# First layer's attention: value products of two steps issued together, maxima over pairs of PSUM banks, scores in three single banks

## What was changed

Three things change in `attend`, which also loses its branches for the causal layer (they were not taken in the first layer). The maximum products of two heads fill a tile of two banks, and one DVE reduction takes 128x1024 to two maxima; there are two such tiles, where there were three single banks, and the two transposes use the same two tiles. The scores go to three single banks, each with its own exponential of 128x512. The value products of steps n-2 and n-1 are issued together at the end of steps with even `kb`; steps with odd `kb` have none.

```diff
-    BANKS = 3
-    TURN = GH
+    SIDES, PAIRS = 2, 2
+    BANKS, S_BANKS = 2, 3
+    TURN = PAIRS
...
-        ps_s = psum(f"d{l}_ps_s", 4)
-        ps_m = [psum(f"d{l}_ps_m{i}") for i in range(BANKS)]
+        ps_s = [psum(f"d0_ps_s{i}") for i in range(S_BANKS)]
+        ps_m = [psum(f"d0_ps_m{i}", PAIRS) for i in range(BANKS)]
...
             # ACT
-                    for pair in range(2):
+                    for h in range(GH):
                         if inside(n, STEPS):
-                            act.wait_ge(s_mm, 2 * n + pair + 1)
+                            number, r, _ = s_item(b, offset, h)
+                            act.wait_ge(s_mm, number + 1)
                             wait(act, pv, n - PROBS + 1)
-                            act.activation(
-                                probs[:, offset % PROBS, 2 * pair:2 * pair + 2, 0:wide],
-                                pair_scores(kb, pair),
-                                ACT.Exp, scale=L.scale).then_inc(exps, 1)
-                        if pair == 0 and kb == LAG and inside(u - 1, UNITS):
+                            act.activation(probs[:, offset % PROBS, h, :], ps_s[r][:, :], ACT.Exp, scale=L.scale
+                                           ).then_inc(exps, 1)
+                        if h == 1 and kb == LAG and inside(u - 1, UNITS):
...
             # DVE
-                                dve.tensor_reduce(maxima[:, h, qb:qb + 1], ps_m[r][:, :], AX.X, ALU.max
-                                                  ).then_inc(drained, 1)
+                            dve.tensor_reduce(maxima[:, SIDES * pair:SIDES * (pair + 1), qb],
+                                              ps_m[r][:, :].rearrange("p (h n) -> p h n", h=SIDES),
+                                              AX.X, ALU.max).then_inc(drained, 1)
...
             # PE
-                    wait(pe, exps, exps_before(kb, n, pair))
-                    for i in range(2):
-                        h = 2 * pair + i
-                        ...
-                    mm.then_inc(s_mm, 1)
+                    for side in range(SIDES):
+                        number, r, free = s_item(b, offset, SIDES * pair + side)
+                        wait(pe, exps, free)
+                        h = SIDES * pair + side
+                        pe.matmul(ps_s[r][:, :], k[g][0:M_ROW + 2, h, kb * P:(kb + 1) * P], q[g][0:M_ROW + 2, h, :],
+                                  start=True, stop=True).then_inc(s_mm, 1)
...
-                    bank = next_bank(b, offset, h)
-                    mm = pe.matmul(bank[:, 0:wide], q[g][0:M_ROW, h, qb * P:(qb + 1) * P],
-                                   k[g][0:M_ROW, h, 0:wide], start=True, stop=True)
+                    banks = next_bank(b, offset, pair)
+                    for side in range(SIDES):
+                        h = SIDES * pair + side
+                        mm = pe.matmul(banks[:, side * SEQ:(side + 1) * SEQ],
+                                       q[g][0:M_ROW, h, qb * P:(qb + 1) * P], k[g][0:M_ROW, h, :],
+                                       start=True, stop=True)
                     mm.then_inc(filled, 1)
...
                     scores(b, offset, 0)
                     for_maxima(b, offset, 0)
                     scores(b, offset, 1)
                     for_maxima(b, offset, 1)
-                    for_maxima(b, offset, 2)
-                    with_v(b, offset - LAG)
-                    for_maxima(b, offset, 3)
+                    if kb % 2 == 0:
+                        with_v(b, offset - 2)
+                        with_v(b, offset - 1)
```

More of the change, by code:

```diff
@@ L1259, in attend @@
 def attend(nc, L, w):
-    l = L.index
     UNITS = BATCH * GROUPS
@@ L1273, in attend @@
     RUNS = [part_runs([pair[i] for pair in L.products]) for i in range(2)]
-    USED = len(L.products) * ROW
-    causal = l == 1
-    LEAD = 2 * TPB if causal else 2 * TPB - 1
-    BANKS = 3
-    TURN = GH
-    TURN_AT, LOAD_AT = (0, 0) if causal else (1, 2)
-    LAG = 2 if causal else 1
+    SIDES, PAIRS = 2, 2
+    LEAD = 2 * TPB - 1
+    BANKS, S_BANKS = 2, 3
+    S_BATCH = PER_BATCH * GH
+    TURN = PAIRS
+    TURN_AT, LOAD_AT, LAG = 1, 2, 1
     PROBS = 4
@@ L1285, in attend @@
         S = lambda name: L.semaphore(f"d_{name}")
[L1286 to L1296, removed]
-        ps_s = psum(f"d{l}_ps_s", 4)
-        ps_m = [psum(f"d{l}_ps_m{i}") for i in range(BANKS)]
-        ps_o = psum(f"d{l}_ps_o")
+        q = [sb(f"d0_q{g}", [P, GH, SEQ], F32R) for g in range(GROUPS)]
+        k = [sb(f"d0_k{g}", [P, GH, SEQ], F32R) for g in range(GROUPS)]
+        v = sb("d0_v", [P, GROUPS, TPB, GH, VC])
+        probs = sb("d0_probs", [P, PROBS, GH, SEQ])
+        maxima = sb("d0_maxima", [P, GH, TPB])
+        m_parts = sb("d0_m_parts", [P, 2, GH, TPB])
+        mT = sb("d0_mT", [2 * GH * TPB, 2, P])
+        o = sb("d0_o", [P, SEQ])
+        inv = sb("d0_inv", [P, 2, TPB, GH])
+        out = sb("d0_out", [P, TPB, P])
+        ps_s = [psum(f"d0_ps_s{i}") for i in range(S_BANKS)]
+        ps_m = [psum(f"d0_ps_m{i}", PAIRS) for i in range(BANKS)]
+        ps_o = psum("d0_ps_o")
         qk_in = [S(f"qk_in{g}") for g in range(GROUPS)]
@@ L1307, in attend @@
         s_mm, exps, pv, o_copied, o_inv = S("s_mm"), S("exps"), S("pv"), S("o_copied"), S("o_inv")
-        minus_one, o_zero, selected = S("minus_one"), S("o_zero"), S("selected")
-        tile_rows = sb(f"d{l}_rows", [P, 2, 2, ROW_W])
-        index = sb(f"d{l}_index", [P, 2, 2], I32)
+        minus_one, o_zero = S("minus_one"), S("o_zero")
+        tile_rows = sb("d0_rows", [P, 2, 2, ROW_W])
+        index = sb("d0_index", [P, 2, 2], I32)
         row_in = [S(f"row_in{i}") for i in range(2)]
@@ L1316, in attend @@
         dispatched = S("dispatched")
-        dispatch_pool, dispatch_act, dispatch_pe, dispatch_dve = dispatch(L, w, sb, ps_m[0], ps_m[1], dispatched)
+        dispatch_pool, dispatch_act, dispatch_pe, dispatch_dve = dispatch(
+            L, w, sb, ps_m[0][:, 0:SEQ], ps_m[1][:, 0:SEQ], dispatched)
         LOADS = len(RUNS[0]) + len(RUNS[1]) + 1
@@ L1342, in attend @@
         for n in range(-LEAD, STEPS + TPB):
-            for h in range(GH):
+            for pair in range(PAIRS):
                 if 0 <= n + LEAD < STEPS:
-                    items[n, h] = len(items)
+                    items[n, pair] = len(items)
             if (n % TPB == TURN_AT and 0 <= n // TPB + 1 < UNITS) or (n % TPB == LAG + 1 and 0 <= n // TPB - 1 < UNITS):
@@ L1357, in item, with s_item @@
             return PER_LOOP * (b - 1) + number, number % BANKS
[L1359 to L1382, removed]
+        def s_item(b, offset, h):
+            nb, g, kb, _, _ = at(b, offset)
+            place = GH * (TPB * g + kb) + h
+            if place >= S_BANKS:
+                free = S_BATCH * nb + place - S_BANKS + 1
+            else:
+                free = S_BATCH * (nb - 1) + max(p for p in range(S_BATCH) if p % S_BANKS == place) + 1
+            return S_BATCH * nb + place, place % S_BANKS, free
         with nc.Block() as block:
@@ L1432, in _ @@
                 for g in range(3):
-                    if USED < M_ROW:
-                        sp.wait_ge(cleared, 2 * (1, 2, GROUPS)[g])
+                    sp.wait_ge(cleared, 2 * (1, 2, GROUPS)[g])
                     load(0, g)
@@ L1442, in _ @@
                 dispatch_pool(pool)
[L1444 to L1447, removed]
+                for g in range(GROUPS):
+                    pool.memset(k[g][0:M_ROW, :, :].bitcast(F32), 0.0).then_inc(cleared, 1)
+                    pool.memset(q[g][0:M_ROW, :, :].bitcast(F32), 0.0).then_inc(cleared, 1)
                 pool.memset(tile_rows[:, :, :, :], 0.0).then_inc(rows_zero, 1)
@@ L1476, in step @@
                 def step(b, offset):
[L1477 to L1484, removed]
+                    nb, g, kb, _, u = at(b, offset)
                     if kb >= TPB - 2 and inside(u, UNITS):
@@ L1497, in step @@
                     _, _, kb, n, u = at(b, offset)
-                    for pair in range(2):
+                    for h in range(GH):
                         if inside(n, STEPS):
-                            act.wait_ge(s_mm, 2 * n + pair + 1)
+                            number, r, _ = s_item(b, offset, h)
+                            act.wait_ge(s_mm, number + 1)
                             wait(act, pv, n - PROBS + 1)
-                            wide = SEQ - first(kb)
-                            act.activation(
-                                probs[:, offset % PROBS, 2 * pair:2 * pair + 2, 0:wide],
-                                pair_scores(kb, pair),
-                                ACT.Exp, scale=L.scale).then_inc(exps, 1)
-                        if pair == 0 and kb == LAG and inside(u - 1, UNITS):
+                            act.activation(probs[:, offset % PROBS, h, :], ps_s[r][:, :], ACT.Exp, scale=L.scale
+                                           ).then_inc(exps, 1)
+                        if h == 1 and kb == LAG and inside(u - 1, UNITS):
```

(40 more changed lines are left out.)

## The program it belongs to

```python
xn = layernorm(x)
q = (xn @ Wq + bq).reshape(16, 512, 16, 8) @ Wp          # per head
k = (xn @ Wk + bk).reshape(16, 512, 16, 8) @ Wp
v = (xn @ Wv + bv).reshape(16, 512, 16, 8)
scores = einsum('bnhi,bmhi->bnhm', q, k) / sqrt(8)
s = einsum('bnhm,bmhe->bnhe', softmax(scores), v)        # L0 attention
x = x + s * silu(moe(xn))
# ... the second layer, with latent causal attention, follows
```

## Where the time went without the edit

| What | Value |
|---|---|
| Time, median of 3 runs (lowest to highest) | 3103.35 us (3100.64 to 3106.88) |
| Profiled execution: its own time / its span | 3101.58 us / 3099.7 us |
| PE busy over the span | 2692.3 us (87%) |
| DVE busy over the span | 1991.1 us (64%) |
| ACT busy over the span | 1378.8 us (44%) |
| L1539, DVE maxima, x1024 | 676.2 us, mean 688 ns |
| L1504, ACT exponentials of 128x1024, x512 | 503.7 us, mean 1022 ns |
| L1612, PE products for the maxima, x1024 | 397.6 us, mean 432 ns |
| L1612, PE weight loads for them, x1024 | 195.9 us, mean 191 ns |
| L1593, PE score products, x1024 | 332.7 us, mean 407 ns |
| L1628, PE value products, x2048 | 267.7 us, mean 594 ns |

### Its profile

How to read it: one execution, slowest core, us unless ns; L and a number is a source line. 1 busy time by engine, 2 the same in 40 slices (tenths; PEclk the granted TensorE clock), 3 DMA queues, 4 the chain that set the end, 5 groups by cost and what they waited for, 6 DMA issues and landing times. The chain is left out here.

```text
span 3099.7 us, 62557 instructions
## 1 busy us (share of the span) xinstructions
PE 2692.3 (87%) x15886; PEld 1845.8 (60%) x15886; DVE 1991.1 (64%) x4849; ACT 1378.8 (44%) x2189; POOL 1117.8 (36%) x1622
## 2 busy tenths in 40 slices
PE   3649999999999779999572899999999997999985
PEld 2424545545545369999561555555555555999974
DVE  2688888888888513221375778888788884333327
ACT  1316666666666512222350455545455554444431
POOL 1031111111111235540012566666666664554100
PEclk9969999999999989999755899999999999999995
DMA  6934444444444376662591777777777774777439
GB/s 221 272 79 72 71 75 70 72 67 74 71 74 71 72 254 213 212 192 71 165 297 47 166 173 168 173 171 173 171 173 167 174 173 129 228 230 225 127 94 281
DMA packets 517053, 465.58 MB, mean 150 GB/s; under 512 B 118416, under 2 KB 376304, under 8 KB 514672
## 3 DMA queue, kind: packets, MB, share of 16 engines
q1 hardware_dynamic: 471120, 396.42, 54.3%
q0 software_dynamic: 20000, 55.68, 5.0%
q10 hardware_dynamic: 25856, 12.59, 1.4%
HBM read 221.14 MB, written 115.41 MB: 109 GB/s over the span
## 5 line engine op out<-in xcount | busy, mean ns | idle before, releaser
L1539 DVE TENSOR_REDUCE d_maxima<-d_ps_m 128x1 f32<-128x512 f32 x1024 | 676.2, 688 | 106.3 <-PE d_ps_m L1612 96.3
L1504 ACT ACTIVATE d_probs<-d_ps_s 128x1024 f32<-128x1024 f32 x512 | 503.7, 1022 | 368.9 <-PE d_ps_s L1593 368.9
L2169 ACT ACTIVATE d_probs<-d_ps_s 128x512 f32<-128x512 f32 (+1 forms) x704 | 371.7, 562 | 412.0 <-PE d_ps_s L2369 404.1
L1612 PE MATMUL d_ps_m<-d_k,d_q 96*128 96x512 f32 x1024 | 397.6, 432 | 19.8 <-DVE d_ps_o L1520 19.3
L1018 PEld LDWEIGHTS c_ps_y<-c_down,c_hT 128*128 128x128 f32 x3328 | 404.7, 192 | 10.9
L1018 PE MATMUL c_ps_y<-c_down,c_hT 128*128 128x128 f32 x3328 | 405.5, 275 | 0.0
L1007 PE MATMUL c_ps_h<-c_xT,c_up 128*128 128x256 f32 x1664 | 399.8, 384 | 0.0
L1042 POOL DMA_INDIRECT routed<-c_y,c_tags x288 | 277.3, 963 | 286.7 <-DVE c_y L1117 213.3
L1472 POOL DMA_INDIRECT slots_in<-d_rows,d_index x128 | 124.0, 969 | 691.0 <-DMA d_rows<-xn 632.0
L1612 PEld LDWEIGHTS d_ps_m<-d_k,d_q 96*128 96x128 f32 x1024 | 195.9, 191 | 275.8 <-DVE d_maxima L1539 220.9
L2369 PE MATMUL d_ps_s<-d_qk 98*128 98x512 f32 (+3 forms) x1024 | 331.8, 376 | 31.0 <-DMA d_qk<-d_mT 30.9
(11 more groups left out here) (292 smaller groups left out, 3494.0 us busy)
## 6 DMA issues: line engine op xcount, KB each, us to landing
d_qk<-d_parts SPq DMA_DIRECT2D x768, 128.0 KB
c_down<-in_down SPq DMA_DIRECT2D x152, 256.0 KB, 2.9
d_x<-d_x_parts SPq DMA_DIRECT2D x192, 128.0 KB, 2.4
c_up<-in_up SPq DMA_DIRECT2D x76, 258.0 KB, 2.7
c_up<-in_up SPq DMA_DIRECT2D x76, 256.0 KB, 2.7
c_rows<-slots_in SPq DMA_DIRECT2D x144, 132.0 KB, 2.6
d_q<-q SPq DMA_DIRECT2D x128, 128.0 KB
d_rows<-xn SPq DMA_DIRECT2D x256, 64.0 KB, 2.4
```

What stands on the lines that cost most here:

```text
L1504: act.activation(probs[:, offset % PROBS, 2 * pair:2 * pair + 2, 0:wide], pair_scores(kb, pair), ACT.Exp, scale=L.scale).then_inc(exps, 1)
L1539: dve.tensor_reduce(maxima[:, h, qb:qb + 1], ps_m[r][:, :], AX.X, ALU.max).then_inc(drained, 1)
L1612: mm = pe.matmul(bank[:, 0:wide], q[g][0:M_ROW, h, qb * P:(qb + 1) * P], k[g][0:M_ROW, h, 0:wide], start=True, stop=True)
L2169: act.activation(probs[kb][:, i * heads:(i + 1) * heads, :], ps_s[r][:, 0:heads * wide].rearrange("p (h n) -> p h n", h=heads), ACT.Exp, s ...
```

## A guess before measuring

VectorE, with only two tiles, was to bound the loop: 2 x 6.25 + 1.45 = 13.95 us a unit, 0.7 to 0.8 more; 64 units give about +45 us, a little less taken. Predicted 3140 us, range 3065 to 3180.

## On the chip

The kernel now needs 1.2% more time.

| | Before | Changed |
|---|---|---|
| Time, median of 4 runs (lowest to highest) | 3102.51 us (3100.64 to 3106.88) | 3140.07 us (3135.01 to 3141.87) |
| Profiled execution: own time / span | 3101.58 / 3099.7 us | 3138.53 / 3136.4 us |
| First to last value product | 228.9 to 1069.4 us | 237.2 to 1108.9 us |
| First to last maximum | 207.0 to 1050.4 us | 210.6 to 1083.1 us |

The ratio of the runs is 1.0116, 95% interval 1.0099 to 1.0134 (the two medians alone give 1.0121): slower. From the start of the first value product to that of the last the stage takes 871.7 us instead of 840.5, 31.2 more.

The account below looks back on a forecast made before the run.

Parts of the forecast that it names:

- a loop from block to block: From one double value block to the next: 6.25 us, longer than TensorE's 5.75 and today's 6.08 for two steps.
- the loop with the transposes of the result: One of a unit's two loops: 6.25 us plus about 0.55 for transposing the result, forecast at 6.80 us.
- the one with the transpose of the maxima: The unit's other loop: 6.25 us plus about 0.9 of waits around that transpose, forecast at 7.15 us.
- the two reductions: VectorE's two paired maxima within the loop, at 1.2 us each: 2.4 us.
- the release of a tile with the weight load behind it: Within the loop, after the two reductions and before TensorE fills the last pair: 0.2 us.
- the transposes of the result: TensorE's transposes of a unit's result, adding about 0.55 us to one of its two loops.
- The last pair with the entry into the block: End of the loop: 0.46 us for filling the last pair and 0.1 for entering the double value block.
- the 45 of the sum: Whole stage: 0.7 to 0.8 us more a unit, over 64 units about +45 us.
- The transpose of the maxima: Takes a tile in the rotation; TensorE stops until the first pair is drained, the next pair waits too: about 0.9 us.
- The gain that TensorE alone should have had: Were TensorE the only limit, a unit would fall by 1.1 us, some 50 to 70 us in all.
- a rival: Reductions keep up, TensorE stays the limit with fewer switches, ending near 3055 us; faster by over 0.2% had chance 0.25.
- The wait for the copy of the result: Value products' wait for that copy, 0.51 us a unit before the change, was to drop out.

## Afterwards

### Why the prediction was right

The main cause of the 1.16% is that the value products of two steps are issued as one block while VectorE has only two tiles of score products to reduce. The block keeps TensorE for 1.83 us, VectorE then idles for 1.0 to 1.1 us in every loop, and TensorE's products later stand idle for reductions, 42.2 us in the whole run against 0.3 before. Issuing the value products step by step again, with all else of the change kept, brought the time to 3094.6 us (0.9979 of before); moving the value products alone, with nothing else of the change, made the kernel before slower (1.0086).

**VectorE's loop sets the end, not TensorE.** The prediction summed a loop from block to block: block, two scores, first pair, two reductions, release, last pair. That held. With the reductions cut from 1.22 to 0.69 us the changed kernel ran in 3083.9 us, 0.9945 of before, while with the exponentials cut from 0.60 to 0.38 us it stayed at 1.0085.

**The sizes of the loops.** Forecast were 6.80 us for the loop with the transposes of the result and 7.15 us for the one with the transpose of the maxima; 6.52 and 7.08 were measured in an ordinary unit. The block was put at 1.85 us and took 1.83, a paired reduction at 1.2 and took 1.22 by itself. Three terms were too large: the two reductions, put at 2.4 us, took 2.31, since four in a row take 4.62; the release of a tile with the weight load behind it, put at 0.2, took about 0.1 (second reduction done at about 710.21 us, next filling at 710.31); and the transposes of the result, put at 0.55, took 0.41 (706.28 to 706.69 us). The last pair with the entry into the block was too small, 0.56 for 0.66. So an ordinary unit took 13.60 us where 13.95 was forecast, against 13.29 from block to block before (the prediction had counted 13.25).

**The total came so near by luck.** Over 64 units this mechanism accounts for some 20 us (0.31 x 64), not for the 45 of the sum, from which the forecast took a little off. The rest of the measured 37.6 us has sources that the prediction did not have: some 9 us of waits for ScalarE where new sequences begin (below; they do not appear with the value products issued step by step), 4.7 us in the run-up ahead of the first value product, and 3.6 us ahead of the stage, where nothing changed.

**The transpose of the maxima.** That it takes a tile in the rotation and holds up TensorE twice was forecast at about 0.9 us a unit. The trace shows 0.46 us ahead of the transpose and 0.59 ahead of the next pair, 1.05 us. This is the larger part of the wait: the other loop is only 0.38 us longer than the 6.14 us that TensorE's own work in it takes (16 products of 0.23, 2.05 for the block, 0.41).

**The gain that TensorE alone should have had.** The prediction put it at 50 to 70 us and let a rival end near 3055 us by it. The gain exists and was slightly over-sized: with both reductions and exponentials cut the kernel took 3056.67 us, 0.9848 of before, about 45 us less. Of the 2.7% between that and the changed kernel, halving the reductions alone brought 1.7%, and halving the exponentials about 0.3% alone but 1.0% once the reductions were halved.

**What the prediction left out.** It put ScalarE at nothing. For an ordinary unit of the changed kernel that held: with the exponentials halved its loops were still 6.53 and 7.08 us. But where a new sequence begins, every fourth unit, the first loop took 7.11 us instead of 6.52. The rotation of the three score banks starts again at bank 0 there, and a sequence has 64 scores, one more than 21 turns of three, so the new sequence's first score goes to the bank that the last one has just filled and waits 0.50 us for its exponential. With the exponentials halved this loop took 6.52 us. The 15 changes of sequence at 0.58 us are some 9 us, about the 0.3% that halving the exponentials brought; no run let the rotation go on across sequences. Behind VectorE, ScalarE is the second limit: with the reductions halved alone the scores' weight loads waited 54 us for exponentials in a stretch of 400 us, and the kernel took 3083.9 us, where with both halved it took 3056.67. So reductions that kept up would not have been enough for the rival's 3055 us.

**The wait for the copy of the result** was forecast to drop out, 0.51 us a unit. It did: the value products show no idle time before them in the changed kernel.

The Trainium skill, in "Perfetto Trace Analysis", section "Optimizing Scalar/DVE Operations", says that grouping into larger operations helps throughput if the engine is saturated, and that an engine that isn't but causes bubbles elsewhere may do better with smaller ones. Here grouping did save busy time (1.22 us for a pair, 1.38 us for two singles), but VectorE was busy 305 of 400 us, not saturated, and made TensorE wait, which is the second case. Smaller reductions alone were no cure, though: with single maxima in three banks the kernel with the double block was still slower than before (1.0086), and an ordinary unit of it took 13.58 us against 13.60 with pairs.

### What to carry to other kernels

Before gathering an engine's work into longer blocks, add up the loop of the engine that it feeds: it can drain only the tiles that were full when the block began, so a block longer than that work becomes idle time which the feeding engine pays back later. Longer blocks and grouped instructions can save work (the value products' busy time fell from 267.7 to 246.8 us, the reductions' from 676.2 to 599.1) and still lose when two tiles are all that lies between the engines. Cutting each consumer's work by half, one at a time and then together, tells which one holds the loop and which comes next. And let a rotation of buffers run on across the outer loop, or check where it starts again: a count that the number of buffers does not divide can put two neighbours into the same buffer there.

### What the runs showed of the hardware

A reduction over two half banks (2 x 256 elements) took 693 ns, as one over a single bank of 512 did (691 ns, median): crossing from one PSUM bank to the next inside an instruction showed no cost. The exponentials' mean of 603 ns overstates what a row of them needs, since they overlap: eight in a row took 4.03 us in the changed kernel, 0.50 us each, against 1.02 us for one over two banks before.
